# Storing q's parts once, storing batch 1 later, and another order around the expert blocks

### What does this kernel compute?

```python
x = x + 0.5 * ffn(layernorm(x))      # ffn: x + msa(ln(x)), then x + moe(ln(x))
x = x + attn(layernorm(x))           # 16 query heads of 8, 4 key/value heads, rotary positions
x = x + 0.5 * ffn(layernorm(x))
# msa:  16 heads of 8; softmax(q k^T / sqrt(8)) v, over all 512 tokens of a batch, then w_proj
# attn: the same with rotated q and k, each key/value head used by 4 query heads, then w_o
# moe:  logits = x @ gate_w + gate_b; the one expert of 8 with the largest logit:
#       gelu(x @ w1[e]) @ w2[e], hidden size 512
```

### What does the change do?

The scratch of q holds each part once (16 rows and not 32), so a batch's q is stored with two DMAs and not four. A load of q brings the 16 rows twice, which makes the order of the rows hi, lo, hi, lo; the loads of k bring each part doubled (hi, hi, lo, lo), with a source that is read twice. The counts of the semaphores follow. The stores of batch 1 in both streams are taken out of `low_part` and are issued by GpSimd only when k of group 3 has been loaded; ScalarE's wait for them moves from the start of `main` to the last quarter of group 0, whose buffer they read. In stream 0, five of the seven further input loads are issued after the first row maxima and not at the start. In the opening of stream 1, TensorE's and ScalarE's part starts one expert block later, and VectorE's steps (normalising batch 1, rotating, low parts) and GpSimd's stand in another order; in both streams the statistics of batch 2 (`norms(-2, ...)`) come before the first maxima. Before the last ffn's experts a pause of 23 steps is parted into 16 and 3 around the tails' writes.

```diff
--- before.py
+++ after.py
@@ -442,7 +442,7 @@
 
         def stored(eng, i, b):
 
-            size = (64, 32)[i]
+            size = 32
             if b in (1, 2):
                 eng.wait_ge(s.first_stored[i], size)
             wait(eng, s.stored[i], size * (b - 1))
@@ -451,18 +451,17 @@
 
             at = b % B * G
             for part in parts:
-                for copy in range(2 - i):
-                    r = HD * ((2 - i) * part + copy)
-                    eng.dma_start((c.q_scratch, c.k_scratch)[i][at:at + G, :, r:r + HD, :].rearrange("g t d n -> (g t) (d n)"),
-                                  (hi, lo)[part](b)[i]).then_inc(done, 16)
-                    yield
+                r = HD * part
+                eng.dma_start((c.q_scratch, c.k_scratch)[i][at:at + G, :, r:r + HD, :].rearrange("g t d n -> (g t) (d n)"),
+                              (hi, lo)[part](b)[i]).then_inc(done, 16)
+                yield
 
         def straight(eng, i, part):
 
             dst, done = ((c.Q, s.q_loaded[0]), (c.K, s.k_loaded[0] if label else s.k_first))[i]
             for tile in range(2):
                 for copy in range(2):
-                    r = TILE * tile + HD * (2 * part + copy if i == 0 else 2 * copy + part)
+                    r = TILE * tile + HD * (2 * copy + part if i == 0 else 2 * part + copy)
                     eng.dma_start(dst[r:r + HD, 0:KSLOT].bitcast(F32).rearrange("d (a n) -> d a n", a=PAIRS),
                                   (hi, lo)[part](0)[i][2 * HD * tile:2 * HD * (tile + 1), :]).then_inc(done, 16)
                     yield
@@ -579,15 +578,18 @@
                 if n >= SLOTS or label:
                     clear_rows(g)
                 for tile in range(2):
-                    sp.dma_start(c.Q[TILE * tile:TILE * tile + ROWS, g * KSLOT:(g + 1) * KSLOT].bitcast(F32),
-                                 c.q_scratch[n % NG, tile, :, :]).then_inc(s.q_loaded[g], 16)
+                    for copy in range(2):
+                        r = TILE * tile + 2 * HD * copy
+                        sp.dma_start(c.Q[r:r + 2 * HD, g * KSLOT:(g + 1) * KSLOT].bitcast(F32),
+                                     c.q_scratch[n % NG, tile, :, :]).then_inc(s.q_loaded[g], 16)
                 if n == 1 or n % G == 0:
                     stored(sp, 1, n // G + 1)
                 for tile in range(2):
-                    for copy in range(2):
-                        r = TILE * tile + 2 * HD * copy
+                    for part in range(2):
+                        r = TILE * tile + 2 * HD * part
                         sp.dma_start(c.K[r:r + 2 * HD, g * KSLOT:(g + 1) * KSLOT].bitcast(F32),
-                                     c.k_scratch[n % NG, tile, :, :]).then_inc(s.k_loaded[g], 16)
+                                     c.k_scratch[n % NG, tile, HD * part:HD * (part + 1), :].rearrange("(o d) n -> o d n", o=1)
+                                     .broadcast_to((2, HD, KSLOT))).then_inc(s.k_loaded[g], 16)
 
             def rows_of_max(n):
 
@@ -604,7 +606,7 @@
 
             def opening():
                 if label == 0:
-                    for b in range(1, B):
+                    for b in range(1, EARLY + 1):
                         load_x(sp, c, a, b)
                     sp.dma_start(c.zero_rows.rearrange("r (a n) -> (r a) n", n=KSLOT // 8), c.zero[:, :]).then_inc(c.zeroed, 16)
                 else:
@@ -631,6 +633,9 @@
                 for n in range(1, 4):
                     load(n)
                 rows_of_max(0)
+                if label == 0:
+                    for b in range(EARLY + 1, B):
+                        load_x(sp, c, a, b)
                 for n in range(last):
                     if n + 1 < last:
                         rows_of_max(n + 1)
@@ -662,8 +667,9 @@
                 for _ in write_tails(sp, 0, range(E)):
                     pass
                 routed(0)
-                yield from pause(NBLK)
+                yield from pause(16)
                 yield from write_tails(sp, 1, range(0, E, 2))
+                yield from pause(NBLK - 16 - E // 2)
                 routed(1)
 
             return opening, main, tail
@@ -717,6 +723,10 @@
                 if not apart(b):
                     stored(pool, i, b)
                 nc.gpsimd.tensor_tensor(lo(b)[i].bitcast(F32R), full(b)[i], hi(b)[i], ALU.subtract).then_inc(s.lo[i], 1)
+                if not apart(b):
+                    store_both(i, b)
+
+            def store_both(i, b):
                 pool.wait_ge(s.lo[i], b + 1)
                 for _ in store(pool, i, b, s.stored[i], (0, 1)):
                     pass
@@ -750,9 +760,9 @@
                     root_early(0)
                     yield from pause(4)
                     root_early(1)
-                    yield
+                    yield from pause(4)
                     combine_outputs(EARLY)
-                    yield from pause(5)
+                    yield from pause(3)
                     rotate(0, 1)
                     yield
                     low_part(0, 1)
@@ -771,6 +781,9 @@
                         norm_again(plan.normed_again(n))
                     if n == -3:
                         norm(EARLY)
+                        pool.wait_ge(s.k_loaded[3], 64)
+                        for i in range(2):
+                            store_both(i, 1)
                     if n < 0:
                         continue
                     if k == 1:
@@ -984,7 +997,7 @@
                         project(kind, i)
 
             def loaded(n):
-                pe.wait_ge(s.q_loaded[n % SLOTS], 32 * (1 + label) + 96 * (n % SLOTS == 0) + 64 * (n // SLOTS))
+                pe.wait_ge(s.q_loaded[n % SLOTS], 64 + 32 * label + 64 * (n % SLOTS == 0) + 96 * (n // SLOTS))
                 if n % SLOTS or label:
                     pe.wait_ge(s.k_loaded[n % SLOTS], 64 * (n // SLOTS + 1) + 64 * (n % SLOTS == 0))
                 else:
@@ -1021,7 +1034,7 @@
                 else:
                     pe.wait_ge(past.s.freed, past.plan.done["dve"])
                     pe.wait_ge(past.s.evacuated, past.plan.done["act"])
-                    yield from pause(EARLY_AT + 4)
+                    yield from pause(EARLY_AT + 5)
                 for n, kt in FIRST + SECOND:
                     group(n, kt)
                     if label:
@@ -1199,10 +1212,11 @@
                 nc.scalar.activation(c.warm[:, :], c.zero[:, 0:1], ACT.Exp)
                 if label:
                     blocks.all_stored(act, HALVES * NBLK)
-                for i in range(2):
-                    stored(act, i, 2)
                 for n in range(last):
                     for kt in range(QT):
+                        if n == 0 and kt == QT - 1:
+                            for i in range(2):
+                                stored(act, i, 2)
                         wait(act, s.pv, QT * n + kt - 3)
                         for j in range(J):
                             x = (n * QT + kt) * J + j
@@ -1440,8 +1454,8 @@
                     yield
                 for kt in range(QT):
                     norms(G * b - 10, kt)
-                if gathers:
-                    yield from pause(2)
+
+            def early_norm(b):
                 dve.wait_ge(s.moments[0], b + 1)
                 if b:
                     filled(dve, "z", b - 1)
@@ -1454,21 +1468,32 @@
                     yield from pause(EARLY_AT)
                 yield from early(0)
                 if label == 0:
+                    early_norm(0)
                     yield from early(1)
+                    early_norm(1)
                     for i in range(2):
                         low_first(i)
                     nc.vector.memset(cols(c.Q, KSLOT, (SLOTS - 1) * KSLOT).bitcast(F32), 0.0).then_inc(c.q_clear, 1)
                 else:
+                    yield from pause(2)
+                    early_norm(0)
                     yield
                     yield from early(1)
+                    yield from pause(3)
+                    rotate_first(0)
                     yield
-                    rotate_first(0)
-                    yield from pause(2)
+                    early_norm(1)
+                    yield
                     low_first(0)
+                    yield
                     rotate_first(1)
                     yield from pause(2)
                     low_first(1)
-                    yield from pause(4)
+                    yield
+                for kt in range(QT):
+                    norms(-2, kt)
+                if label:
+                    yield from pause(3)
                 for qt in range(QT):
                     for half in range(2):
                         take_max(0, qt, half)
@@ -1476,8 +1501,6 @@
                         yield
 
             def main():
-                for kt in range(QT):
-                    norms(-2, kt)
                 split_max(0)
                 copy_rows(0)
                 all_maxima(1)
@@ -1764,7 +1787,7 @@
```

(2 more changed lines are left out.)

### What did one profiled run look like?

The page is one execution under the profiler, slowest core; times in us unless marked ns, Lnnn a source line. Parts: engine busy times, 40 slices in busy tenths (PEclk is TensorE's granted clock), DMA queues, the critical chain, the costliest instruction groups (busy, mean ns, idle before and its releaser), DMA issues.

```text
span 1543.3 us, 34954 instructions
## 1 busy us (share of the span) xinstructions
PE 1388.1 (90%) x12036; PEld 678.6 (44%) x12036; DVE 1177.7 (76%) x1898; ACT 1102.0 (71%) x2124; POOL 644.8 (42%) x983
## 2 busy tenths in 40 slices
PE   3699999999999886999999999999999999999975
PEld 1233334344339874333333333333333343335875
DVE  6788888888955255888888888888888888883541
ACT  2387877787775452788888888887878877777543
POOL 5222344542226555434554353133234544223743
PEclk8699999999999987999999999999999999999998
DMA  5344433432112315423332333333333333201234
GB/s 130 96 134 121 107 102 108 113 95 83 44 29 64 105 52 150 108 67 95 99 84 74 96 95 95 94 81 82 86 92 88 83 91 102 65 23 42 75 95 119
DMA packets 101485, 137.57 MB, mean 89 GB/s; under 512 B 29792, under 2 KB 72160, under 8 KB 101312
## 3 DMA queue, kind: packets, MB, share of 16 engines
q1 hardware_dynamic: 70768, 85.69, 19.6%
q0 software_dynamic: 24256, 45.31, 12.0%
q10 hardware_dynamic: 6288, 4.34, 1.0%
HBM read 79.05 MB, written 53.51 MB: 86 GB/s over the span
## 4 chain that ended last, share of the span: by engine, by line
PE 55%; DVE 27%; issue 7%; DMA 5%; POOL 2%; SPq 2%; ACT 1%; DVEq 0%; POOLq 0%; ACTq 0%
DVE maxima L1239 23%; PE banks L873 15%; PE banks L860 11%; PE banks L844 11%; PE banks L1589 4%; PE banks L901 4%; PE banks L1598 3%; PE banks L927 2%; PE banks L883 2%; DMA k_scratch<-hi 1%; PE banks L908 1%; DVE stats L1317 1%; PE banks L943 1%; DVE split L1247 1%; POOL by_token L1572 1%
## 5 line engine op out<-in xcount | busy, mean ns | idle before, releaser
L1239 DVE TENSOR_REDUCE maxima<-banks 128x2 f32<-128x1024 f32 x768 | 924.5, 1222 | 166.0 <-PE banks L844 157.1
L1210 ACT ACTIVATE work<-banks 128x512 f32<-128x512 f32 x1536 | 829.4, 598 | 169.9 <-PE banks L860 155.1
L844 PE MATMUL banks<-K,Q 64*128 64x512 f32 x1536 | 570.9, 461 | 52.0 <-DVE maxima L1239 34.9
L860 PE MATMUL banks<-Q,K 64*128 64x512 f32 x1536 | 569.7, 453 | 0.4
L873 PE MATMUL banks<-work,V 128*18 128x256 f32 x6144 | 483.4, 387 | 1.5 <-ACT work L1210 0.8
L844 PEld LDWEIGHTS banks<-K,Q 64*128 64x128 f32 x1536 | 229.6, 190 | 206.5 <-DVE maxima L1239 131.8
L860 PEld LDWEIGHTS banks<-Q,K 64*128 64x128 f32 x1536 | 230.5, 187 | 178.2 <-ACT work L1210 133.1
L873 PEld LDWEIGHTS banks<-work,V 128*18 128x18 f32 x6144 | 103.6, 96 | 276.6 <-issue 203.0
L719 POOL TENSOR_TENSOR lo<-full,hi 128x512 fp32r<-128x512 f32 x40 | 51.1, 1276 | 251.2 <-ACT hi L1086 148.0
L1652 DVE COPY work<-w 128x512 f32 x88 | 43.9, 500 | 89.5 <-PE banks L1589 78.0
L1598 PE MATMUL banks<-w,work 128*128 x736 | 102.1, 284 | 2.9 <-issue 1.4
(11 more groups left out here) (193 smaller groups left out, 1269.8 us busy)
## 6 DMA issues: line engine op xcount, KB each, us to landing
Q<-q_scratch SPq DMA_DIRECT2D x188, 128.0 KB, 2.6
K<-k_scratch SPq DMA_DIRECT2D x376, 64.0 KB, 2.5
Q<-zero_rows SPq DMA_DIRECT2D x182, 64.0 KB, 2.2
q_scratch<-hi POOLq DMA_DIRECT2D x40, 256.0 KB, 4.7
q_scratch<-lo POOLq DMA_DIRECT2D x40, 256.0 KB, 6.8
k_scratch<-hi POOLq DMA_DIRECT2D x20, 256.0 KB, 4.5
k_scratch<-lo POOLq DMA_DIRECT2D x20, 256.0 KB, 6.1
work<-sorted_x SPq DMA_DIRECT2D x76, 66.0 KB, 1.9
```

The lines of the kernel that those rows point to most:

```text
L844: fill(nc.tensor.matmul(bank, q4[parts(j), n % SLOTS, j // 2, qt * P:(qt + 1) * P], k4[parts(j), n % SLOTS, j // 2, :], start=True, stop=T ...
L860: nc.tensor.matmul(scp[x % EXPS][:, :], k4[parts(j), n % SLOTS, j // 2, kt * P:(kt + 1) * P], q4[parts(j), n % SLOTS, j // 2, :], start=Tr ...
L1210: nc.scalar.activation(prob[:, kt, j ^ 1, :], scp[x % EXPS][:, :], ACT.Exp, scale=SCALE).then_inc(s.probs, 1)
L1239: nc.vector.tensor_reduce(c.maxima[:, at:at + 9:8], c.banks[:, k * S:(k + 2) * S].rearrange("p (m n) -> p m n", m=2), AX.X, ALU.max).then_ ...
```

### How fast was the old version?

| what | value |
|---|---|
| time, median of 3 runs (lowest to highest) | 1540.12 us (1537.32 to 1542.91) |
| the profiled execution: its time; its span | 1544.99 us; 1543.3 us |
| TensorE matmul busy | 1388.1 us (90%) |
| VectorE busy | 1177.7 us (76%) |
| ScalarE busy | 1102.0 us (71%) |
| GpSimd busy | 644.8 us (42%) |
| TensorE busy, 0 to 80 us; 540 to 580; 580 to 620 | 42.70 us; 34.62 us; 24.81 us |
| DMA share, 0 to 80 us; 540 to 580; 580 to 620 | 0.47; 0.20; 0.52 |
| DMA traffic of the kernel | 137.57 MB: q1 19.6%, q0 (GpSimd) 12.0% of 16 engines |
| q_scratch stores from GpSimd | 80 of 256 KB, median 4.7 us (hi) and 6.8 us (lo) to landing |

### What was expected?

Waits for group 1's loads were taken to bound the two openings, with engines back to back between them. 1540.1 - 6 (first opening) - 4 (middle) - 1.5 (order) + 1 (ScalarE's wait) = about 1530 us, range 1522 to 1538.

### Faster or slower?

New time over old: 0.9865, so faster.

The changed kernel takes 1520.05 us (median of 4 runs, 1518.63 to 1522.78); the kernel before took 1540.42 us in the same session. The ratio is 0.9865, with a 95% interval of 0.9846 to 0.9885: 20.8 us less (0.0135 x 1540.4). The profiled executions have spans of 1543.3 us before and 1517.8 us after, so the two traces differ by 25.5 us, some 5 us more than that; sizes are therefore taken from the ratios, and the traces say where they arise.

What follows compares the result with a forecast made beforehand.

Steps and rivals of the forecast that it cites:

- two openings: The first 60 us and the restart near 600 us, where group 1 waits for its loads; the change acts there.
- Group 1's loads in the first opening: First opening: loads land near 42 to 43 us, group 1's maxima start near 43 instead of 49.05, 6 us gained.
- Middle: Restart near 600 us: with batch 1's stores away, loads come before TensorE is ready, near 600; 4 us gained.
- The order: Among the expert blocks: the other order loosens a TensorE wait of 3.46 us; 1.5 us gained.
- A load more per group is hidden: Between the openings engines run back to back, so a store fewer or a load more per group is hidden.
- half a store saved: First opening: half of the first q store no longer precedes group 1's loads; 5 to 7 us instead of 12.12.
- The wait of ScalarE for the late stores: Before the last quarter of group 0's exponentials, ScalarE waits for batch 1's late stores; 1 us lost in all.
- The way to slower: Both openings: late stores of 12 to 17 us hold ScalarE by 8 us, loads gain nothing; 1548 us; slower 0.06.

### Why was the prediction wrong?

The forecast was 1530 us, with 1522 to 1538 as its range; the kernel takes 1520.05 us. Faster was right. The gain is 20.8 us and not 10.

The change has four parts: the writes of the tails (`empty` rows behind each expert's rows in `sorted_x`) moved among the expert blocks; batch 1's stores and five input loads made later; VectorE's and GpSimd's steps in another order around those blocks; and q stored once, its copies and k's made by loads with a source that is read twice.

**The main cause.** The largest single part of the gain is the moved writes of the tails: the kernel before with this edit alone takes 1526.23 us, 12.8 us less (ratio 0.9917). SyncE issues its DMAs in program order, and the last tails of the second half stood between the load of block 22 and that of block 23, with a wait until they had landed. At the end of the first 23 expert blocks of each ffn TensorE sat idle (3.94 us in the first) and then ran at 1.2 GHz for a while: the step from one gelu to the next there took 7.12 and 9.01 us before, and 2.46 and 2.45 with the edit alone, 11.2 us less in all. The two largest intervals overlap (9.5 to 15.9 us here, 6.2 to 14.3 for the next part), so the rank of the first two is that of their middle values. The other parts, each put alone into the kernel before, give: later stores of batch 1 and later input loads 10.3 us, the other order around the expert blocks 6.3 us, q stored once and copied by the loads a loss of 4.5 us. The sum is 24.9 us of gain; together they measure 20.8. The intervals of the parts are 6 to 8 us wide, so that difference is not clear of noise.

**The step that failed.** The sum (6 in the first opening, 4 in the middle, 1.5 for the order, less 1 for a new wait of ScalarE) has no term for the tails' writes, though the edit was in the diff; alone it measures 12.8 us. It was put at nothing without a reason. The description of the change places this edit before the last ffn's experts; the code of `tail` runs in both streams, so it acts in both ffns, near 515 and near 1470 us. The forecast said that the change acts in two openings; the chain of waits of the kernel before holds the other place: the tails' DMA at 516.54, then the block's load, then TensorE at 520.71.

**Group 1's loads in the first opening: the step was right, its worth was not.** They were to land near 42 to 43 us, and the maxima start at 42.68 (49.05 before). The store of q's low part took 7.17 us, near the 5 to 7 counted for it. But the gain of 6 us became 1.8 at the first exponential (57.21 against 59.03), since the rows of maxima, an 8 KB load that the exponentials need, then took 10.37 us to land. The store's own time is also a poor measure: in the trace with only the tails moved, where the opening is the code of before, the same store took 7.07 us and the load behind it 9.81, against 12.12 and 4.14, so that from the store's start to the load's end it is 17.4 and 16.8 us. There the first exponential came at 56.38, mainly because the store began 2.4 us earlier. With the late transfers alone it came at 54.87.

**Middle: the sum of loads and order was about right, by two errors.** 4 us were counted for the loads and 1.5 for the order. From the last gelu of the first 23 expert blocks to the first exponential of the next attention there are 91.28 us before and 84.90 after, 6.4 us less. In one trace each, the late transfers alone bring that to 83.81 us, the order alone to 86.30, the tails' writes alone to 88.22; q stored once alone raises it to 96.42. In the change with q stored twice again it is 79.53 us, so q stored once in this form takes 5.4 us back. The two terms were too small, and this loss, which had no term, hid it.

**The order: mis-sized.** 1.5 us were counted from one TensorE wait of 3.46 us; alone it measures 6.3 us. That wait was the last of several: VectorE stood 4.94 us in a wait for GpSimd's root of batch 1 and then had 1.8 us of weight copies and a rotation in arrears. From the last gelu of the first 23 blocks to the last of the next 23 it took 67.23 us, and 62.81 with the order alone.

**"A load more per group is hidden": true between the openings, false in them.** In steady state nothing moves (the first exponential is 3.31 us earlier than before at group 4, 3.33 at group 28). In an opening twelve loads of k stand close together, and each, with a source read twice as its outer dimension of 2, moves as if on two DMA engines: 2.05 packets of 4096 bytes in flight, against 8.5 before. An estimate from these numbers: twelve loads of 16 packets are 8 packets of 0.16 us per load on each of the two, 15.4 us in all, and the two loads of 8 KB that bring the maxima start when the last of them is through. With q stored twice again and k loaded plainly the changed kernel takes 1513.01 us; with q stored once but k's 8 rows as the outer dimension, with as many DMAs and bytes, 1508.16 us. So the form of the transfers turned storing q once into a loss; the forecast had booked it as half a store saved, at no cost. Whether it is a gain in the better form isn't shown: the ratios are 0.9782 (0.9751 to 0.9813) with it and 0.9819 (0.9797 to 0.9840) with q stored twice, the intervals overlap, and the better form changes q's stores too (2.8 us in the median for the low part, against 5.4). The Trainium skill, page "DMA: Bandwidth & Descriptors", section "Why a DMA increments its semaphore by 16 and not by 1", says that the number of engines of one DMA is the largest up to 16 that divides the slowest dimension of both access patterns. By that rule it would be 2 here and 8 with the rows outside; the traces agree for the first (2.05 packets in flight), and for the second too: with k's loads alone under way the number in flight is most often 8 and never above 9. No run shows which engines they are.

**The wait of ScalarE for the late stores, 1 us, is not seen.** From the first exponential of group 0 to that of group 4 in the first opening it is 49.56 us after and 51.05 before.

**The way to slower.** It supposed that the late stores hold ScalarE and that the loads gain nothing. The late transfers alone gave 10.3 us, so it did not come; the collision that did come was between k's loads and the rows of maxima.

### What carries over to other kernels?

Read every hunk against the chain of waits, the smallest too: a DMA that an in-order issuer sends between two stages, with a wait for its landing, cost 4.7 and 6.6 us here at its two places, and moving it a few blocks earlier was the smallest edit and, by the middle values, the largest gain. When loads make the copies, compare the form with the many rows outermost and the copy inside (the rows of maxima then landed in 1.94 and not 8.69 us), and look at how many packets are in flight, not at the bytes. And when several loads come in a burst, ask what small transfer stands behind them, on the engines and in the issuer's program.

### What did the runs show of the hardware that was not expected?

- A 64 KB load with a doubled source as its outer dimension of 2 kept 2 packets of 0.16 us in flight, 47 to 59 GB/s in all; in the kernel before, where all loads of the opening are plain, 8.5 were in flight. An 8 KB load to 2 rows, behind twelve of them, took 8.69 and 10.37 us to land, with most engines idle.
- Such a load also costs more to issue: 0.58 to 0.66 us each on SyncE's queue in the changed kernel's chain (L590), against 0.42 us for the plain loads of q (L583); with the 8 rows outside it is 0.64 to 0.67 us.
- After an idle time of 3.94 us TensorE's clock was at its lower level, 1.2 GHz: eight equal matmuls took 1.92 and not 1.06 us.
- The first opening varied by 2.65 us between two executions with the same code in it (first exponential at 59.03 and 56.38 us in the kernel before and in the one with only the tails moved). It is one candidate for the gap between the 25.5 us of the two traces and the 20.8 us of the ratio; no run settles that.
